# AdaLN attention and mixture of experts on one core: first group's q and k rows placed by matmuls instead of DRAM round trips

## The chip, the cores and the metric

The kernel runs on one core of one Trainium2 chip. The metric is the device time of one execution in microseconds (us). The engines are TensorE (PE, with its weight loads as PEld), VectorE (DVE), ScalarE (ACT), GpSimd (POOL) and SyncE (SP), which issues most DMAs. Each has its own instruction stream; they wait for each other on semaphores.

## What is computed

Two batches of 512 tokens of width 256, 32 query heads of width 8 on 8 key/value heads, then 8 experts of width 1024 with at most 128 tokens each:

```python
mod = (_silu(L0_c) @ L0_wmod).reshape(L0_c.shape[0], 6, 1, -1)
sa, ca, ga, sb, cb, gb = (mod[:, 0], mod[:, 1], mod[:, 2], mod[:, 3], mod[:, 4], mod[:, 5])
ga = (2 * (ga >= 0) - 1) * jnp.maximum(jnp.abs(ga), 0.25)
gb = (2 * (gb >= 0) - 1) * jnp.maximum(jnp.abs(gb), 0.25)
h = _layernorm(x, axis=-1) * (1 + ca) + sa
x = x + ga * attention(h)      # q, k, v with bias, rope, softmax(q k / sqrt(8)) v, Wo
h = _layernorm(x, axis=-1) * (1 + cb) + sb
x = x + gb * experts(h)        # top-1 gate, capacity 128, gelu(d w1) w2, scatter back
```

Rope turns each head's vector by the token's angle: `q * cos + rot_half(q) * sin`.

## The kernel before

**Layout.** A group is one key/value head of one batch with its four query heads: 16 groups (`NG`). A tile is 128 rows of k and q channels by 512 tokens; each batch has three tiles (rows 0 to 63 of tile 0 are all k heads, the rest of tile 0 are q heads 0 to 7, tile 1 has heads 8 to 23, tile 2, of 64 rows, heads 24 to 31). Tiles 0 to 2 are batch 0, tiles 3 to 5 batch 1.

**Words in two parts.** The scores are computed by fast one-pass matmuls on words of type fp32r. To keep accuracy each rotated word is split in a high and a low part, and the contraction of 8 channels is written out as 32 rows (every high/low combination of q and k). `qx` and `kx` hold these rows for four groups at a time (`SLOTS`), in two halves of the partitions (`BASE`); row 32 to 61 of each half are zero on one side (`ZERO_ROW`), and the last two (`SHIFT_ROW`) carry minus the row maximum against ones in `kx`.

**How rows get there.** `rope_split` (L738, DVE) makes the parts of tiles 0 and 1, the loop at L466 (POOL) those of tiles 2 to 5. A DMA writes the parts with their copies to `qx_scratch` and `kx_scratch` in DRAM, and `load_group` (L348, SP) reads a group's rows back into the slots. Group 0 goes this way too: L333 to L344 on SP.

**Start.** SP loads the inputs (L310 to L326). PE computes the shift and scale columns of the first modulation (L1009), DVE takes row statistics and normalises `x` (L720) after POOL's power (L447), PE transposes (`transpose_x`, L1015), DVE and ACT modulate into `hT`, PE projects (`project`, L1022), ACT adds the bias (L591), PE turns half of each head (`rotate`, L1038), DVE or POOL finish the rope. `keep_clock` are filler matmuls on the identity. The rest of the modulation is made as rows, batch by batch on two partitions (`mod_rows`, L1045), copied by ACT (`copy_rows`), and written to and read back from DRAM in the loop (L395, L398, L401); a transpose (L1211) makes columns of two of them.

**Maxima and the loop.** For each group, `max_scores` (L1096) computes scores of 128 queries against 512 keys for two heads at a time into one of two double banks, and DVE reduces them (`take_max`, L771), one of 8 reductions a group. PE is up to two pairs ahead, since a pair waits until the pair before the last was reduced. 14 pairs run ahead of the loop (8 of group 0, 6 of group 1); between them `second_batch` does pieces of batch 1's projections. Then `period(g)` runs 16 times in four steps `j`: exponent scores (`exp_scores`), ACT's exponentials (L648), maxima of a later group, and the product with the values (`values`, L1140).

**Order.** Each engine's order is written out by hand. Of PE's, what stands between start and loop is:

```python
            project(0)
            pe.wait_ge(mod_saved, 2)
            rotate(0)
            project(1)
            project_v(0)
            rotate(1)
            project(2)
            mod_rows(0)
            mod_rows(1)
            rotate(2)
            transpose_x(1)
```

with waits left out; then come the pairs of group 0 with a piece of `second_batch` after every second one.

## Time and profile before

| | us |
|---|---|
| median of 3 runs | 328.62 (328.26 to 330.14) |
| the profiled execution's own time | 328.26 |
| its span, first to last instruction | 326.5 |
| busy: PE / DVE / ACT / POOL | 303.2 / 229.2 / 165.5 / 98.1 |
| mean granted clock of PE | 0.974 of full speed |

All times behind are of the profiled execution, counted from the first instruction of its span. A view called the chain of waits follows the end of the program back: at each step to what released it, or to the instruction before it on its engine. "Busy" of PE is modelled from starts, so that it is no measure of how full the array is. A group of rows in the timeline has its start, its length, the engine, the line, the operation, and in brackets the idle time before it with what ended that.

### The profile page before, as it was taken

To read this page: it belongs to the slowest core of one execution; us is meant where nothing else is said; L and a number is where in the kernel's file an instruction comes from. 1 tells how busy PE (TensorE), PEld (TensorE's weight loads), DVE (VectorE), ACT (ScalarE), POOL (GpSimd) and SP (SyncE) were. 2 spreads that over 40 slices of the span, in tenths; PEclk is the share of its full clock that TensorE was granted. 3 is DMA by queue.
4 is the path that set the end of the run, shared out by engine and by line. 5 is a ranking of instruction groups with operands and counts; after the bars stand their busy time and mean duration, and the time that the engine had idled before them with its cause. 6 is when DMAs were issued, how large, how long until landed. Compare 5 with 4: busy or idle time off the path is not lost.

```text
span 326.5 us, 4736 instructions
## 1 busy us (share of the span) xinstructions
PE 303.2 (93%) x1743; PEld 160.0 (49%) x1743; DVE 229.2 (70%) x369; ACT 165.5 (51%) x320; POOL 98.1 (30%) x100
## 2 busy tenths in 40 slices
PE   7689887999999999999999999999987799999991
PEld 4342343333334334334343343345455599999990
DVE  6845889899999989999999899724657513223321
ACT  1013314678777887887878878874510022111110
POOL 6470769438995000000000000000005743222231
PEclk9799997899999999999999999999997999999997
DMA  7707625676445743354335422401204159000100
GB/s 225 270 11 231 189 68 149 242 259 183 141 129 185 217 145 81 135 179 139 93 129 179 142 82 89 132 2 47 84 0 162 58 143 318 30 31 32 32 29 27
DMA packets 25408, 40.95 MB, mean 125 GB/s; under 512 B 3429, under 2 KB 17029, under 8 KB 25258
## 3 DMA queue, kind: packets, MB, share of 16 engines
q1 hardware_dynamic: 23098, 33.70, 32.8%
q0 software_dynamic: 2288, 6.96, 6.6%
q8 instruction: 14, 0.23, 0.3%
q14 instruction: 8, 0.07, 0.1%
HBM read 30.28 MB, written 10.53 MB: 125 GB/s over the span
## 4 chain that ended last, share of the span: by engine, by line
PE 82%; DVE 12%; issue 2%; ACT 2%; POOL 1%; POOLq 0%; DVEq 0%; ACTq 0%
PE bank L1114 20%; PE bank L1140 18%; PE max_pair L1103 10%; PE max_pair L1365 9%; PE bank L1380 8%; DVE sb_negmax L774 5%; PE bank L1026 2%; PE max_pair L1161 1%; PE bank L1326 1%; DVE sb_probs L720 1%; PE bank L1034 1%; PE max_pair L1188 1%; PE max_pair L1147 1%; PE max_pair L997 1%; PE bank L1042 1%
## 5 line engine op out<-in xcount | busy, mean ns | idle before, releaser
L774 DVE TENSOR_REDUCE sb_negmax<-max_pair 128x2 f32<-128x1024 f32 x128 | 150.5, 1219 | 14.7 <-PE max_pair L1103 14.6
L648 ACT ACTIVATE sb_probs<-bank 128x512 f32<-128x512 f32 x256 | 134.0, 604 | 37.0 <-PE bank L1114 36.6
L1114 PE MATMUL bank<-sb_qx,sb_kx 64*128 64x512 f32 x256 | 88.6, 473 | 0.9 <-ACT sb_probs L648 0.9
L1114 PEld LDWEIGHTS bank<-sb_qx,sb_kx 64*128 64x128 f32 x256 | 36.0, 187 | 69.6 <-ACT sb_probs L648 62.4
L1140 PE MATMUL bank<-sb_probs,sb_vx 128*18 128x512 f32 x512 | 68.3, 605 | 0.5
L1103 PE MATMUL max_pair<-sb_kx,sb_qx 62*128 62x512 f32 x256 | 57.1, 437 | 2.7 <-DVE sb_negmax L774 2.6
L525 POOL TENSOR_TENSOR sb_rstd<-sb_rstd,sb_minus_half 128x4 f32<-128x4 f32 x2 | 2.1, 1028 | 142.1 <-DVE sb_rstd L715 142.1
L1103 PEld LDWEIGHTS max_pair<-sb_kx,sb_qx 62*128 62x128 f32 x256 | 25.1, 188 | 16.8 <-DVE sb_negmax L774 9.9
L676 ACT ACTIVATE sb_late<-max_pair 128x512 f32<-128x512 f32 x16 | 9.6, 597 | 41.1 <-PE max_pair L1365 41.1
L1365 PE MATMUL max_pair<-sb_attn,sb_experts 128*128 128x128 f32 x256 | 29.8, 275 | 0.6 <-DVE sb_attn L951 0.6
L1365 PEld LDWEIGHTS max_pair<-sb_attn,sb_experts 128*128 128x128 f32 x256 | 29.5, 192 | 1.0 <-issue 0.7
L1380 PE MATMUL bank<-sb_experts,sb_late 128*128 128x256 f32 x128 | 29.0, 379 | 0.0
L1380 PEld LDWEIGHTS bank<-sb_experts,sb_late 128*128 128x128 f32 x128 | 23.7, 190 | 2.9
L565 POOL DMA_INDIRECT out<-sb_o_sbuf,sb_token_of x8 | 8.1, 1008 | 36.3 <-DVE sb_token_of L956 24.2
L1140 PEld LDWEIGHTS bank<-sb_probs,sb_vx 128*18 128x18 f32 x512 | 8.8, 96 | 18.0 <-issue 9.0
L982 DVE TENSOR_TENSOR sb_o_sbuf<-bank,sb_late 128x256 f32<-128x256 f32 x8 | 3.4, 425 | 18.5 <-PE bank L1380 18.4
L997 PE MATMUL max_pair<-sb_ident 128*128 128x512 f32 x18 | 11.8, 774 | 3.4 <-DVE sb_rstd L715 1.8
L961 DVE COPY sb_attn<-bank 128x256 f32<-128x256 f32 x7 | 3.0, 425 | 15.6 <-PE bank L1343 15.6
L472 POOL TENSOR_TENSOR sb_experts<-sb_experts 64x512 f32<-64x512 f32 (+1 forms) x4 | 5.1, 1279 | 16.7 <-ACT sb_experts L597 9.2
L1026 PE MATMUL bank<-sb_attn,sb_experts 128*128 128x512 f32 (+1 forms) x20 | 9.7, 605 | 0.5 <-ACT sb_attn L582 0.5
L591 ACT ACTIVATE sb_experts<-bank,sb_bkq 128x512 f32<-128x512 f32 (+1 forms) x5 | 3.4, 686 | 13.0 <-PE bank L1026 13.0
L534 POOL DMA_INDIRECT routed_scratch<-sb_experts,sb_slot_i x8 | 8.8, 1096 | 4.1 <-issue 1.8
(169 smaller groups left out, 276.3 us busy)
## 6 DMA issues: line engine op xcount, KB each, us to landing
sb_experts<-w_in SPq DMA_DIRECT2D x16, 1024.0 KB, 5.5
sb_qx<-qx_scratch SPq DMA_DIRECT2D x32, 128.0 KB, 2.3
sb_kx<-kx_scratch SPq DMA_DIRECT2D x32, 64.0 KB, 2.1
qx_scratch<-sb_experts POOLq DMA_DIRECT2D x3, 512.0 KB, 5.1
routed_scratch<-sb_experts POOLq DMA_DIRECT2D x1, 1040.0 KB, 6.8
sb_probs<-routed_scratch SPq DMA_DIRECT2D x8, 130.0 KB, 2.5
sb_x<-x_in SPq DMA_DIRECT2D x2, 512.0 KB, 4.7
sb_experts<-wmod_in SPq DMA_DIRECT2D x1, 1024.0 KB, 8.1
```

The lines of the kernel that those rows point to most:

```text
L534: pool.indirect_dma_start(routed_dram[:, :], bass.IndirectOffsetOnAxis(ap=slot_i[:, t:t + 1], axis=0), h2x[:, t, :], None, bounds_check=E ...
L565: pool.indirect_dma_start(out[:, :], bass.IndirectOffsetOnAxis(ap=token_of[:, e:e + 1], axis=0), y_slots[:, e % 2, :], None, bounds_check= ...
L648: nc.scalar.activation(probs[:, j % 2, i, :], exp_bank[n % 3][:], ACT.Exp, scale=SCALE).then_inc(tile_taken, 1)
L676: nc.scalar.activation(gelu[:, e % 2, k * FT // 2:(k + 1) * FT // 2, :].rearrange("p f s -> p (f s)"), bank[2 * (e % 2) + k][:], ACT.Gelu_ ...
L774: nc.vector.tensor_reduce(negmax[:, g % 2, :, i, j], max_pair[n % 2][:], AX_X, ALU.max, negate=True).then_inc(slot_taken, 1)
L997: nc.tensor.matmul(bank[to][:, 0:blocks * P].rearrange("p (t q) -> p t q", t=blocks), ident[:], ident[:].unsqueeze(1).to_broadcast([P, blo ...
L1026: last = nc.tensor.matmul(bank[PROJ_BANK[n]][0:r, :], wkqv_sb[:, c, lo:lo + r], hT[:, c, b * T:(b + 1) * T], start=(c == 0), stop=(c == DC ...
L1103: last = nc.tensor.matmul(max_pair[n % 2][:, h, :], qx[rows_h, g % SLOTS, i, j * P:(j + 1) * P].bitcast(F32R), kx[rows_h, g % SLOTS, :].bi ...
L1114: nc.tensor.matmul(exp_bank[n % 3][:], kx[rows_h, g % SLOTS, j * P:(j + 1) * P].bitcast(F32R), qx[rows_h, g % SLOTS, i // HALVES, :].bitca ...
L1140: last = nc.tensor.matmul(o_bank[32 * i:32 * i + WIDE, :], vx[:, at:at + WIDE], probs[:, j % 2, i, :], start=(j == 0 and g % 2 == 0), stop ...
L1365: last = nc.tensor.matmul(bank[2 * (e % 2) + k][:, f * P:(f + 1) * P], w1_sb[e][:, c, f0:f0 + P], routedT[:, c, e * CAP:(e + 1) * CAP], st ...
L1380: last = nc.tensor.matmul(bank[4 + e % 2][:, 0:D], gelu[:, e % 2, f, :], w2_sb[e][:, f, :], start=(f == 0), stop=(f == FT - 1))
```

## The change

Group 0's q and k rows no longer pass through DRAM. POOL makes six 0/1 matrices (`place`: two for q pairs and one for k, each for the high and the low part) from the identity; PE multiplies the parts of tile 0 by them, which puts and repeats the rows in PSUM; DVE copies q pair 0, ACT copies k (adding 1.0 on the rows that were set by clears before) and q pair 1. Only tile 0 keeps its rope on DVE, tile 1 goes to POOL. The second batch is normalised on POOL. V goes through ACT and POOL. The later modulation is computed as columns by thin matmuls and written to DRAM word by word. `qx` except slot 0 is cleared once on POOL, ahead of the power. The clear of `o_bank` is gone. Of PE's order, most pieces that stood ahead of the first maxima stand between them now.

```diff
@@ PE, ahead of the maxima
             project(0)
+            project(1, [0])
             pe.wait_ge(mod_saved, 2)
             rotate(0)
-            project(1)
-            project_v(0)
-            rotate(1)
-            project(2)
-            pe.wait_ge(wmod_rest_in, 16)
-            mod_rows(0)
+            project(1, [1])
+            project(2, [0])
+            def place_rows(i, a):
+                return nc.tensor.matmul(bank[PLACE_BANK[i]][:], place[:, i, a, :].bitcast(F32R),
+                                        parts_0[:, a, :].bitcast(F32R), start=(a == 0), stop=(a == PARTS - 1))
+            pe.wait_ge(place_done, HALVES * PARTS * (PAIRS + 1))
             pe.wait_ge(rot_read, 1)
-            mod_rows(1)
-            rotate(2)
-            transpose_x(1)
+            for a in range(PARTS):
+                pe.wait_ge(split_by_dve, a + 1)
+                for i in (PAIRS, 0, 1):
+                    last = place_rows(i, a)
...
+            rotate(1)
+            pe.wait_ge(first_q_in, 1)
+            pe.wait_ge(first_k_in, 1)
             for n in range(TB):
                 for i in range(PAIRS):
                     max_scores(0, n, i)
-                second_batch(n)
+                    second_batch(PAIRS * n + i)
...
@@ PE, second_batch
                 if piece == 0:
+                    project(2, [1])
+                elif piece == 1:
+                    project_v(0)
+                elif piece == 2:
+                    rotate(2)
+                    pe.wait_ge(wmod_rest_in, 16)
+                    pe.wait_ge(rot_copied, 1)
+                    mod_columns()
+                elif piece == 3:
+                    pe.wait_ge(cols_saved, 4)
+                    transpose_x(1)
+                elif piece == 4:
                     pe.wait_ge(hT_by_act, 3)
-                    pe.wait_ge(vx_done, TB)
+                    pe.wait_ge(v_copied, 1)
                     project(3)
...
@@ PE, modulation
-            def mod_rows(half):
+            def mod_columns():
+                for m in range(4):
+                    for c in range(DC):
+                        col = (m * DC + c) * B
+                        for k in range(DC):
+                            last = nc.tensor.matmul(bank[MOD_BANK][:, col:col + B],
+                                                    wmod_sb[:, k, (m + 2) * D + c * P:(m + 2) * D + (c + 1) * P],
+                                                    silu[:, k, :], start=(k == 0), stop=(k == DC - 1))
...
@@ PE, late
-                    nc.tensor.transpose(bank[2][:, 0:2 * B * DC], cols_rows,
-                                        ident[0:2 * B * DC, 0:2 * B * DC]).then_inc(cols_done, 1)
@@ POOL, start
-            for h in range(HALVES):
-                nc.gpsimd.memset(kx[BASE[h] + ZERO_ROW:BASE[h] + SHIFT_ROW].rearrange("p a b -> p (a b)"),
-                                 0.0).then_inc(rows_clear, 1)
+            pool.wait_ge(place_clear, 1)
+            for a in range(PARTS):
+                for i in range(PAIRS + 1):
+                    for h in range(HALVES):
...
+                        nc.gpsimd.tensor_copy(to.bitcast(F32R), ident[:, lo:lo + HD].unsqueeze(2).to_broadcast(
+                            [P, HD, PARTS])).then_inc(place_done, 1)
+                        pool.wait_ge(place_done, n)
+            nc.gpsimd.memset(qx[:, 1:].rearrange("p a b c -> p (a b c)"), 0.0).then_inc(rows_clear, 1)
+            pool.wait_ge(rows_clear, 1)
             for b in range(B):
                 pool.wait_ge(var_done, b + 1)
                 nc.gpsimd.tensor_tensor(rstd[:, ts], rstd[:, ts], minus_half[:, ts],
                                         ALU.pow).then_inc(rstd_done, 1)
-                nc.gpsimd.memset(qx[BASE[b] + ZERO_ROW:BASE[b] + SHIFT_ROW].rearrange("p a b c -> p (a b c)"),
-                                 0.0).then_inc(rows_clear, 1)
+            for t in range(TB, NT):
+                nc.gpsimd.tensor_scalar(xn[:, t, :], xres[:, t, :], meanvar[:, t, 0:1], rstd[:, t:t + 1],
+                                        ALU.subtract, ALU.mult).then_inc(xn_by_pool, 1)
...
-            for n in range(2, 6):
+            for n in range(1, 6):
+                if n in (2, 4):
+                    save_v(n // 2 - 1)
@@ ACT
-            for n in range(3):
-                add_bias(n)
-            copy_rows(0)
-            copy_rows(1)
+            add_bias(0)
+            add_bias(1)
+            act.wait_ge(placed, 1)
...
+            nc.scalar.activation(kx[:, 0, :].bitcast(F32R), bank[PLACE_BANK[PAIRS]][:], ACT.Identity,
+                                 bias=k_ones).then_inc(first_k_in, 1)
+            act.wait_ge(placed, 3)
+            nc.scalar.copy(qx[:, 0, 1, :].bitcast(F32R), bank[PLACE_BANK[1]][:]).then_inc(first_k_in, 1)
+            copy_rotated(1)
+            add_bias(2)
+            copy_v(0)
             copy_rotated(2)
+            copy_columns()
             modulate(1, 0)
...
             add_bias(5)
+            copy_v(1)
             act.wait_ge(first_turned, 1)
@@ DVE
+            nc.vector.memset(place[:].rearrange("p a b c -> p (a b c)"), 0.0).then_inc(place_clear, 1)
+            link(nc.vector.memset(k_ones, 0.0))
+            for h in range(HALVES):
+                link(nc.vector.memset(k_ones[BASE[h] + ZERO_ROW:BASE[h] + BROWS], 1.0))
...
-            rope_split(0)
-            rope_split(1)
-            normalise(1, xn, rstd_done, xn_done)
-            save_v(0)
+            rope_split()
+            nc.vector.tensor_copy(qx[:, 0, 0, :].bitcast(F32R), bank[PLACE_BANK[0]][:]).then_inc(first_q_in, 1)
...
-                if n == TB:
-                    save_v(1)
-            nc.vector.memset(o_bank[:], 0.0).then_inc(o_clear, 1)
@@ SP
-                if a == PARTS - 1:
-                    sp.dma_start(q_rows(0, 0, G), q_parts(0, 0, G)).then_inc(q0_written, 16)
                 sp.dma_start(k_rows(0)[:, a], copies(tile_parts[0][0:Q_ROW, a, :])).then_inc(kx_written, 16)
-            sp.wait_ge(q0_written, 16)
-            for h in range(HALVES):
-                sp.dma_start(qx[BASE[h]:BASE[h] + ROWS, 0, :, :],
-                             qx_dram[0:G].rearrange("(i h) r t -> h r i t", h=HALVES)[h]).then_inc(qk_in[0], 16)
-            sp.wait_ge(kx_written, 16 * PARTS)
-            for h in range(HALVES):
-                sp.dma_start(kx[BASE[h]:BASE[h] + ROWS, 0, :], kx_dram[0]).then_inc(qk_in[0], 16)
...
-            sp.dma_start(mod_dram.rearrange("m b d -> b m d"),
-                         mod_pair.rearrange("b (m d) -> b m d", m=4)).then_inc(mod_written, 16)
+            sp.dma_start(mod_dram.rearrange("m b (c p) -> p (m b c)", p=P),
+                         mod_cols.rearrange("p m b c -> p (m b c)"),
+                         allow_slow_non_contiguous=True).then_inc(mod_written, 16)
```

How this moves instructions shows best in the order of PE. From the first projection (L1026) to the first maxima (L1103) stood, before:

```order
L1026 MATMUL bank<-sb_attn,sb_experts 128x512 x2
L1042 MATMUL bank<-sb_experts 128x512
L1026 MATMUL bank<-sb_attn,sb_experts 128x512 x2
L1034 MATMUL bank<-sb_experts,sb_attn 128x64 x8
L1042 MATMUL max_pair<-sb_experts 128x512
L1026 MATMUL max_pair<-sb_attn,sb_experts 64x512 x2
L1048 MATMUL max_pair<-sb_experts,sb_silu 2x512 x2
L1048 MATMUL bank<-sb_experts,sb_silu 2x512 x2
L1042 MATMUL max_pair<-sb_experts 64x512
L1019 MATMUL bank<-sb_ident,sb_probs 128x128 x8
L1103 MATMUL max_pair<-sb_kx,sb_qx 128x512 x4
```

and stand now, where L1044 is the projection, L1061 the turn, L1091 the placing, L1144 the maxima and L1053 V:

```order
L1044 MATMUL bank<-sb_attn,sb_experts 128x512 x3
L1061 MATMUL bank<-sb_experts 128x512
L1044 MATMUL bank<-sb_attn,sb_experts 128x512
L1044 MATMUL bank<-sb_attn,sb_experts 64x512
L1091 MATMUL max_pair<-sb_parts_53,sb_place 128x512 x2
L1091 MATMUL bank<-sb_parts_53,sb_place 128x512
L1091 MATMUL max_pair<-sb_parts_53,sb_place 128x512 x2
L1091 MATMUL bank<-sb_parts_53,sb_place 128x512
L1061 MATMUL bank<-sb_experts 128x512
L1144 MATMUL max_pair<-sb_kx,sb_qx 128x512 x2
L1044 MATMUL bank<-sb_attn,sb_experts 64x512
L1144 MATMUL max_pair<-sb_kx,sb_qx 128x512 x2
```

V of batch 0, half of projection 2, the modulation, the third turn and the second batch's transposes have moved behind the first pair; six placing matmuls and the turn of tile 1 stand directly ahead of it.

Behind the sixth pair, still on PE, stood before (L1120 turns the maxima of group 0):

```order
L1042 MATMUL bank<-sb_experts 128x512
L1103 MATMUL max_pair<-sb_kx,sb_qx 128x512 x4
L1026 MATMUL bank<-sb_attn,sb_experts 64x512 x2
L1103 MATMUL max_pair<-sb_kx,sb_qx 128x512 x2
L1120 MATMUL bank<-sb_ident,sb_negparts 32x128
L1042 MATMUL bank<-sb_experts 128x512
L1103 MATMUL max_pair<-sb_kx,sb_qx 128x512 x2
L1034 MATMUL bank<-sb_experts,sb_attn 128x64 x8
L1103 MATMUL max_pair<-sb_kx,sb_qx 128x512 x2
L1042 MATMUL bank<-sb_experts 64x512
L1103 MATMUL max_pair<-sb_kx,sb_qx 128x512 x6
```

while the following come after the second pair now (L1070 is the modulation in columns, L1037 the transposes of the second batch):

```order
L1053 MATMUL bank<-sb_experts,sb_attn 128x64 x8
L1144 MATMUL max_pair<-sb_kx,sb_qx 128x512 x2
L1061 MATMUL bank<-sb_experts 64x512
L1070 MATMUL bank<-sb_silu,sb_experts 128x2 x16
L1144 MATMUL max_pair<-sb_kx,sb_qx 128x512 x2
L1037 MATMUL bank<-sb_ident,sb_probs 128x128 x8
L1144 MATMUL max_pair<-sb_kx,sb_qx 128x512 x2
L1044 MATMUL bank<-sb_attn,sb_experts 128x512 x2
L1144 MATMUL max_pair<-sb_kx,sb_qx 128x512 x2
L1044 MATMUL bank<-sb_attn,sb_experts 128x512 x2
L1144 MATMUL max_pair<-sb_kx,sb_qx 128x512 x2
L1061 MATMUL bank<-sb_experts 128x512
```

Each of the first ten pairs is now followed by a piece of other work. Projections 3 and 4 come three and two pairs later than they did, V of batch 1 and the turn of tile 5 one pair earlier, so that turn 5 now stands ahead of the eleventh pair.

On POOL, from the identity to the second batch's power, stood before:

```order
L435 AFFINE_SELECT sb_ident<-sb_ident 128x128
L437 MEMSET sb_minus_half 128x8
L441 MEMSET sb_kx 30x2048 [waits consts,pool_step]
L441 MEMSET sb_kx 30x2048 [waits rows_clear]
L447 TENSOR_TENSOR sb_rstd<-sb_rstd,sb_minus_half 128x4 [waits var_done,rows_clear]
L450 MEMSET sb_qx 30x4096 [waits rstd_done]
L447 TENSOR_TENSOR sb_rstd<-sb_rstd,sb_minus_half 128x4 [waits var_done,rows_clear]
L450 MEMSET sb_qx 30x4096 [waits rstd_done]
```

and stand now, where L443 are the copies into the 0/1 matrices and L446 is the clear of `qx`:

```order
L429 AFFINE_SELECT sb_ident<-sb_ident 128x128
L431 MEMSET sb_minus_half 128x8
L443 CAST sb_place<-sb_ident 128x16 [waits place_clear,ident_done,pool_step]
L443 CAST sb_place<-sb_ident 128x16 [waits place_done] x3
L443 CAST sb_place<-sb_ident 128x8x2 [waits place_done] x2
L443 CAST sb_place<-sb_ident 128x16 [waits place_done] x4
L443 CAST sb_place<-sb_ident 128x8x2 [waits place_done] x2
L446 MEMSET sb_qx 128x3072 [waits place_done]
L451 TENSOR_TENSOR sb_rstd<-sb_rstd,sb_minus_half 128x4 [waits var_done,rows_clear]
L451 TENSOR_TENSOR sb_rstd<-sb_rstd,sb_minus_half 128x4 [waits var_done,rstd_done]
L455 TENSOR_SCALAR sb_probs<-sb_x,sb_meanvar,sb_rstd 128x256 [waits rstd_done]
L455 TENSOR_SCALAR sb_probs<-sb_x,sb_meanvar,sb_rstd 128x256 x3
```

The clears of `qx` have moved from behind each power to ahead of the first, and the twelve chained copies ahead of that.

## Rows read from the trace of the kernel before

**Rows 1.** Windows: length, busy (count) of PE, PEld, DVE, ACT, POOL; clock, DMA share, GB/s.

```profile
20.00:30.00 10.00, 10.00 (x36) 3.99 (x34) 7.65 (x18) 1.94 (x3) 2.79 (x5) 1.00 0.43 122
...
50.00:60.00 10.00, 8.34 (x32) 3.19 (x32) 9.53 (x10) 4.35 (x9) 7.65 (x9) 0.67 0.52 154
```

**Rows 2.** Chain of waits, 0 to 62 us: start, length, what ended last.

```profile
12.36 2.29 PE max_pair L1019 x8
14.65 2.34 PE max_pair L997 x4
16.99 1.73 PE bank L1026 x4
...
26.90 1.81 PE max_pair L1048 x4
...
36.26 1.91 PE bank L1026 x4
...
48.15 0.43 PE max_pair L1103 x2
48.58 1.00 PE bank L1042 x2
```

**Rows 3.** Timeline, start-up: start, length, engine, line, operation.

```profile
1.34 1.76 DVE L693 MEMSET sb_kx<- 128x2048 f32 x1 [0.40 <-issue]
...
3.23 3.65 POOL L441 MEMSET sb_kx<- 30x2048 f32 x2 [1.62 <-DVE sb_kx L693]
...
4.60 0.45 DVE L699 TENSOR_SCALAR sb_c_exp<-sb_c_exp 128x4 f32<-128x4 f32 x1
...
7.54 1.05 POOL L447 TENSOR_TENSOR sb_rstd<-sb_rstd,sb_minus_half 128x4 f32<-128x4 f32 x1 [0.67 <-DVE sb_rstd L715]
...
8.63 4.64 DVE L720 TENSOR_SCALAR sb_probs<-sb_x,sb_meanvar,sb_rstd 128x256 f32<-128x256 f32 x4 [1.23 <-POOL sb_rstd L447]
8.65 3.50 POOL L450 MEMSET sb_qx<- 30x4096 f32 x1
```

**Rows 4.** Timeline, projection and turn of tile 0.

```profile
6.49 1.92 PE L1009 MATMUL bank<-sb_silu,sb_experts 128*128 128x2 f32 x16
...
19.58 1.10 PE L1042 MATMUL bank<-sb_experts 128*128 128x512 f32 x2 [0.87 <-ACT sb_experts L591]
...
22.69 0.69 DVE L752 TENSOR_TENSOR sb_experts<-sb_experts 128x512 f32<-128x512 f32 x1
```

**Rows 5.** Timeline: first and eleventh pair of maximum scores, DVE beside them.

```profile
32.38 0.73 PE L1103 MATMUL max_pair<-sb_kx,sb_qx 62*128 62x512 f32 x4
...
48.08 0.50 PE L1103 MATMUL max_pair<-sb_kx,sb_qx 62*128 62x512 f32 x2
...
48.72 4.82 DVE L774 TENSOR_REDUCE sb_negmax<-max_pair 128x2 f32<-128x1024 f32 x4
...
53.65 0.48 DVE L815 MEMSET bank<- 128x512 f32 x1
```

**Rows 6.** Groups on POOL: busy and mean ns, then idle before.

```profile
L496 POOL TENSOR_SCALAR sb_experts<-sb_experts 128x512 f32<-128x512 f32 x2 | 3.0, 1506 | 0.2
...
L541 POOL TENSOR_SCALAR sb_probs<-sb_slot_no,sb_g_one 128x128 f32<-128x128 f32 x4 | 2.5, 615 | 0.3
L475 POOL CAST sb_experts<-sb_experts 64x512 fp32r<-64x512 f32 (+1 forms) x4 | 2.4, 606 | 0.3
```

**Rows 7.** Timeline: modulation through DRAM, shift of period 2, its first scores.

```profile
61.84 0.38 SPq L395 DMA_DIRECT2D mod_scratch<-sb_experts  x1
...
66.39 0.35 SPq L398 DMA_DIRECT2D sb_mod_rows<-mod_scratch  x1
...
70.87 1.27 SPq L359 DMA_DIRECT2D sb_qx<-sb_shift_rows  x2
...
75.67 0.50 PE L1114 MATMUL bank<-sb_qx,sb_kx 64*128 64x512 f32 x2
```

**Rows 8.** DMA issues: KB each and median us to landing.

```profile
sb_cT<-c_t_in SPq DMA_DIRECT2D x1, 2.0 KB, 1.9
```

224 lines of the change are left out of this document (114 added, 110 removed).

## The prediction

> **What bounds the kernel now.** I read four views, in this order. The page's slices of the span show TensorE (PE) at nine tenths or more through the whole attention loop; from about 60 us to the end the change leaves PE's order as it was, save one small transpose. So everything is decided before the loop, and there I read windows of 10 us. From 20 to 30 us PE is busy all the time at full clock, while VectorE (DVE) is at 7.65; from 50 to 60 us PE has gaps and the granted clock is 0.67 [rows 1]. Then the chain of waits: up to 17 us it passes through DVE's stalled normalisation and PE's transposes and filler at half speed, then through PE alone [rows 2]. Last, the timeline: when the first scores for the maxima run, when the last ones do, and what the start-up does on GpSimd (POOL) and DVE [rows 3 to 5]. What the reader is to see: the first maxima start at 32.38, but the loop's start is set by the end of a stretch of PE work, not by its beginning. DVE's reductions must come out of that stretch one after another, 1.2 us each; the eleventh starts at 48.72 [rows 5], and from there to the loop the order is the same before and after. I therefore take the start of the eleventh reduction as the measuring point, and add what changes behind it.
>
> **1. The start up to the first projection: 2.6 us earlier.** DVE first clears 768 words for the 0/1 matrices: by the 1.76 us of 2048 words [rows 3] that is 0.66, and three tiny memsets make it 1.0. The step behind its clears, L699 before, would be ready at 4.60 + 1.0 = 5.6. POOL waits for the cleared tile (about 2.05), then makes 12 chained copies of 128x16 words, then clears 3072 words. The clear is 3.50 x 3072/4096 = 2.63. The trace has no such small copy. Bounds: 0.10 as for a POOL memset of one word, against 0.61 for the cast of 128x512 [rows 6]. At 16 words it is nearest to the low end; I take 0.13 and 0.06 between two. So 12 x 0.19 = 2.3, and the clear ends near 7.1. Before, L699, four words, took 0.45 us and ended when POOL's first memset did (3.23 + half of 3.65), and the first normalisation took 3.7 us, until POOL's 3.50 us clear was over [rows 2, 3]. So L699's successor waits to 7.1. From its end (5.05) to the end of POOL's power (8.59) it was 3.55, which gives 10.65. The normalisation now meets no clear: its first tile is there near 11.0, the fourth at 12.1, the eight transposes end at 12.65 and no longer run at half clock (2.29 before). Two filler matmuls at 0.43 a pass take 1.73 instead of 2.34: the first projection starts at 14.4, not 16.99 [rows 2]. The sum's first term is -2.6. Had POOL no clear in the way at all it would be -3.2.
> The Trainium skill (SBUF — State Buffer, "Who interferes with whom") says that a VectorE operation with two SBUF inputs is also held by a GpSimd one that reads SBUF. No row here shows that, since POOL only wrote beside L744 to L752. By that page the sum and the subtraction of the next step would wait as the cast does, some 0.45 each on average, and the kernel would end at 328.6; with the cast alone held, at 327.7.
>
> **2. From the projection to the first maxima.** The projection and half of the next one cover the bias (2.59 from projection to turn before, [rows 4]), so the turn starts at +2.6. From its start to the end of the low part is 22.69 + 0.69 - 19.58 = 3.8. Now POOL normalises the second batch here: four tensor_scalars of 128x256, by the 0.62 of 128 words and 1.51 of 512 [rows 6] some 0.9 each, from 16.5 to 20, each able to hold up a DVE operation until it ends, as the clears did. Bounds: 0, and two whole ones, 1.8. I take a little over the middle, 1.1, since three operations of the split run in that time and at its end the cast and the low part follow each other. The six placing matmuls come in two threes; after the low part one three (0.7) and the turn of tile 1 (1.0) follow, beside the copies to q and k. First maxima at 14.4 + 2.6 + 3.8 + 1.1 + 1.8 = 23.7, against 32.38: 8.7 us earlier. Two round trips through DRAM are gone, but PE was never idle for them.
>
> **3. What PE must still do between the first and the eleventh maximum.** Everything that stood ahead of the maxima now stands among them. In the order shown, with prices from [rows 2, 4]: ten pairs of scores 4.4 (0.43 to 0.44 each); half of projection 2, 0.95; V of batch 0, 1.93; turn 2, 0.95; the modulation as 32 thin passes, 2 x 1.8 = 3.6 by L1009 (1.92 less the last one's tail), where the row form cost 1.81 + 1.72 = 3.5; eight transposes 1.1; projections 3, 4 and 5, 3 x 1.9 = 5.7; turns 3, 4 and 5, 2.9; the turned maxima 0.25; V of batch 1, 1.93. That is 23.7. Two new waits: the transposes need ScalarE's copies of the columns (four small ones, 0.2 to 0.3 each, 0.5 beyond the pair between), and projection 3 needs the modulated second batch, 0.85 more. Together 25.05. The eleventh pair is at 23.7 + 25.05 = 48.75, against 48.08 [rows 5]; its reduction starts 0.5 later, 49.2, against 48.72. The second term of the sum is therefore **+0.5 instead of -8.7**: before, 31.1 us passed from the first projection to that pair; now 34.3, which are 1.5 for the placing matmuls, turn 5, which stood behind the pair, and the waits of steps 2 and 3. They eat the 2.6.
>
> **4. Behind the measuring point.** DVE's clear of o_bank goes: 0.48 [rows 5], of which I credit 0.25, since the half clock there lets PE end last. The transpose of the modulation columns late in the kernel goes: 0.15. POOL has one more tile (6 us of work) and the V sums; its last rope tile lands near 76 instead of 72, and group 8, the first to need it, is loaded five loop periods of 10.9 us after the loop's start. The load of the first shift is issued after the copy of V on ScalarE: about 48.3 to 49.8, needed at 52; cover 0.5 us. Clearing k's rows, the DVE rope of tile 1 and the V sums on DVE had PE beside them: nothing.
> Sum: -2.6 + 3.1 - 0.25 - 0.15 = +0.1 on the profiled execution's own 328.26; I forecast **328.4**, no change. The median of the runs before is 328.62, 0.36 higher, and the same step may lie on either side.
>
> **5. The scattered write.** The modulation now goes to DRAM as 2048 single words. Before, that write was issued at 61.84 and the read behind it at 66.39; the shift of period 2 was issued at 70.87 to 72.14 and its scores ran at 75.67 [rows 7]. SP's queue can be later by about 3 us. Words of 8 bytes, 256 of them, landed in 1.9 us [rows 8], of which the fixed part is unknown: at most 0.12 us for 16 on each of 16 engines, so 128 on each add 0 to 15 us. I take 1 to 3, nothing on the path. The Trainium skill (DMA: Bandwidth & Descriptors, "Rules for kernel authors") says against this change that a non-contiguous last dimension becomes one descriptor per element and should be rearranged.
>
> **The rivals.**
> A, faster: the clock does not fall at 53.3. It fell after a stretch with gaps (8.34 of 10 us busy from 50 on, the granted 0.67 being a mean of both levels, 2.4 and 1.2 GHz), and the scores, exponentials' matmuls and values behind it took up to twice as long [rows 1]. The stretch is there after the change too, but PE is dense until 48.75. Prize: three pairs at 0.35, eight value passes 0.86, five scores at 0.2, about 2.3 with DVE's share off: 326.1. Chance 0.20.
> B, faster: the moved work finds room beside DVE. If the splits do not wait, the copies are faster and the sparse tail begins earlier, part of the 8.7 survives. DVE alone needs 14 x 1.2 = 16.8 against 20.6 now, so up to 3.8: 324.6. PE's sum speaks against it. Chance 0.11.
> C, slower: POOL's start. If a small copy costs as the cast of 512 words does, 0.67 with its wait, 12 of them are 8.0, the clear ends at 12.8 and the power at 13.8; PE has then been idle long enough for the half clock, the projection starts at about 18.3 and the kernel ends 3.8 later: 332.2. It decides once copies and clear end after 9.5, that is above 0.4 a copy. For it speaks that each waits for the one before. Chance 0.10.
> D, slower: the scattered write. Above 3 us more it holds the shift of period 2 and PE's loop, one for one; at 6 us more, +3: 331.4. By the page's rule, taken as the cause of a delay that long, it is this rival. Chance 0.09.
> E: the change doesn't do what it says, and the first maxima still start after 30 because another wait (ScalarE's copy of k behind the bias of tile 1, the clears) comes last. Then PE's work behind them makes it 335. Chance 0.02.
>
> **How the numbers follow.** The forecast's own case has 0.48. Its sizes (1.1 for the stalls between 0 and 1.8, PE's sum to 1, the clock in the first 10 us, the 0.25) make 326.8 to 330.2; 0.42 of it lies within 0.5% (1.6 us, about what a measurement of this kernel can tell from no change), 0.02 below and 0.04 above. Faster: 0.20 + 0.11 + 0.02 = 0.33. Slower: 0.04 + 0.10 + 0.09 + 0.02 = 0.25. Same: 0.42. The range takes in A and D and leaves out most of B and C: 325.4 to 331.6.
>
> **What would show it.** Right: projection near 14.4; first pair near 23.7, its reduction behind it; PE with hardly a gap from there to 48; eleventh reduction at 49.2 within 1 us; no wait on the write of the columns beyond SP. Each step wrong: normalisation still above 1 us for a tile or POOL's clear over after 8 (step 1); the split over 3.8 by other than 1.1 (step 2); PE idle in the 30s (step 3); granted clock 1.00 from 50 to 60 (A); PE waiting near 75 for the shift (D). The forecast is wrong as a whole if the eleventh reduction starts before 47 or after 51.

## The result, and the profile after

The changed kernel takes **343.35 us** (median of 4 runs, 342.9 to 344.05) against 328.81 (4 runs, 328.26 to 330.14): ratio 1.043, 95% interval 1.040 to 1.046, so 14.5 us slower. The forecast was 328.4 with a range to 331.6: wrong, and outside the range. The executions of either kernel lie within 1.9 us of each other here, so the difference is far beyond their noise. The profiled execution took 344.05, its span is 341.9 (326.5 before), its mean granted clock 0.936 (0.974 before).

Six landmarks split the difference of the two spans, 15.4 us. "Pair" is the two matmuls of one `max_scores`, of which PE runs 14 ahead of the loop. "First score product" is the first matmul for the exponentials, "saved output" ScalarE's copies of the eight pairs of groups.

| us from the start | before | after | change up to here |
|---|---|---|---|
| first projection | 16.83 | 16.73 | -0.1 |
| first pair of maxima | 32.38 | 25.53 | -6.9 |
| eleventh pair | 48.08 | 55.48 | +7.4 |
| first score product | 51.7 | 58.9 | +7.2 |
| first saved output | 79.3 | 95.6 | +16.3 |
| last saved output | 237.9 | 253.3 | +15.5 |

So there are two losses: 14.3 us between the first and the eleventh pair (6.9 gained turn into 7.4 lost), and 9.0 between the first score product and the first saved output. Behind them 0.8 comes back and nothing more is lost.

The first loss, in windows of the changed kernel (columns as in [rows 1]; the first and the last of these rows answer to it):

```profile
20.00:30.00 10.00, 9.54 (x39) 4.71 (x38) 6.33 (x9) 3.49 (x6) 8.22 (x10) 1.00 0.39 98
30.00:35.00 5.00, 5.00 (x27) 4.24 (x25) 1.10 (x1) 0.58 (x1) 3.16 (x4) 0.69 0.30 111
35.00:45.00 10.00, 9.79 (x28) 5.53 (x28) 2.58 (x3) 2.88 (x8) 6.92 (x10) 0.50 0.30 111
45.00:50.00 5.00, 5.00 (x13) 1.77 (x14) 3.26 (x3) 1.27 (x2) 1.15 (x2) 0.95 0.48 105
50.00:60.00 10.00, 8.27 (x39) 4.19 (x37) 7.16 (x9) 2.84 (x6) 9.32 (x14) 0.96 0.31 72
```

The reader is to see that PE is busy for 9.8 us of ten from 35 to 45, as intended, but at a granted clock of 0.50, that is 1.2 GHz instead of 2.4. Finer windows show the moment:

```profile
30.00:31.00 1.00, 1.00 (x4) 0.24 (x3) 1.00 (x1) 0.13 (x1) 0.93 (x2) 1.00 0.09 21
31.00:32.00 1.00, 1.00 (x11) 1.00 (x10) 0.10 (x1) 0.45 (x1) 0.92 (x2) 0.93 0.25 72
32.00:33.00 1.00, 1.00 (x6) 1.00 (x6) 0.00 (x0) 0.00 (x0) 0.68 (x2) 0.50 0.34 131
```

It falls within the modulation's thin passes (the 32 matmuls of L1070, from 30.8, each with 128x128 weights and only 2 columns), without the profile showing PE idle. Eleven of them start in the microsecond from 31, six in the one from 32. The changed kernel's chain of waits (start, length, what ended last) tells both losses:

```profile
16.89 2.58 PE bank L1044 x6
...
30.83 5.94 PE bank L1070 x32
...
37.49 1.06 PE bank L1037 x4
...
40.32 3.78 PE bank L1044 x4
...
55.55 0.45 PE max_pair L1144 x2
56.02 3.50 DVE sb_negmax L799 x3
...
67.20 0.98 SPq L351
68.23 0.41 SPq L386
68.69 14.48 DMA mod_scratch<-sb_experts
83.18 0.34 SPq L394
...
85.47 0.60 SPq L351
86.12 4.22 DMA sb_qx<-sb_shift_rows
90.38 0.79 PE bank L1155
```

The thin passes take 5.9 us where the forecast had 3.6. Behind them projection 3 takes 3.78 instead of 1.91 [rows 2]. The eleventh reduction is the first of the three that start at 56.02 (48.72 in [rows 5]). Then the second loss: the scattered write is issued at 68.69, 0.46 behind a load of 1024 KB (L386), and lands 14.5 us later. SyncE (SP) waits for it before it reads the rows, so the loads of group 4 and the shift of group 2 behind it in SP's order come at 83.6 and 85.5 (70.87 in [rows 7]), and PE, which had its scores at 75.67 in [rows 7], stands still. In PE's timeline (idle time before the row in brackets):

```profile
90.38 0.79 PE L1155 MATMUL bank<-sb_qx,sb_kx 64*128 64x512 f32 x1 [7.47 <-DMA sb_qx<-sb_shift_rows]
```

The start-up, timeline of the changed kernel, answering to [rows 3]:

```profile
1.07 0.70 DVE L727 MEMSET sb_place<- 128x768 f32 x1
...
1.60 4.29 PE L1013 MATMUL max_pair<-sb_ident 128*128 128x512 f32 x6 [1.60 <-POOL sb_ident L429]
...
1.94 3.07 POOL L443 CAST sb_place<-sb_ident 128x16 fp32r<-128x16 f32 x12 [0.34 <-DVE sb_place L727]
...
5.07 2.66 POOL L446 MEMSET sb_qx<- 128x3072 f32 x1
...
5.78 1.97 DVE L737 TENSOR_SCALAR sb_c_exp<-sb_c_exp 128x4 f32<-128x4 f32 x1
...
8.21 3.58 PE L1025 MATMUL bank<-sb_silu,sb_experts 128*128 128x2 f32 x16 [2.32 <-DVE sb_silu L739]
...
10.24 1.05 POOL L451 TENSOR_TENSOR sb_rstd<-sb_rstd,sb_minus_half 128x4 f32<-128x4 f32 x1 [2.52 <-DVE sb_rstd L753]
11.33 1.38 DVE L758 TENSOR_SCALAR sb_probs<-sb_x,sb_meanvar,sb_rstd 128x256 f32<-128x256 f32 x4 [1.24 <-POOL sb_rstd L451]
```

The four scalings take 1.38 instead of 4.64, as intended. But DVE's step on four words (L737) is held until POOL's clear ends, the silu comes at 8.16 instead of 5.46, PE waits 2.3 us for it, and its first modulation runs at half clock (3.58 for 16 passes, 1.92 in [rows 4]).

### The profile page after: what moved, and what is told of

It is laid out like the page before. It is cut to its first block, busy times and chain, and to the rows that moved or that the text cites. A ratio compares the mean times of both kernels' runs of the same rounds, so it can differ in the third digit from the quotient of the medians.

```text
span 341.9 us, 4810 instructions
## 1 busy us (share of the span) xinstructions
PE 314.3 (92%) x1772; PEld 170.6 (50%) x1772; DVE 221.6 (65%) x355; ACT 167.4 (49%) x327; POOL 105.8 (31%) x127
## 2 busy tenths in 40 slices
DMA packets 27110, 40.29 MB, mean 118 GB/s; under 512 B 5403, under 2 KB 18987, under 8 KB 26960
## 4 chain that ended last, share of the span: by engine, by line
PE 81%; DMA 5%; DVE 5%; POOL 2%; issue 2%; SPq 1%; ACT 1%; POOLq 0%; DVEq 0%; ACTq 0%
PE bank L1155 19%; PE bank L1181 17%; PE max_pair L1144 10%; PE max_pair L1401 8%; PE bank L1416 8%; DMA mod_scratch<-sb_experts 4%; PE bank L1044 3%; PE bank L1070 2%; PE bank L1061 2%; PE max_pair L1013 1%; DMA sb_qx<-sb_shift_rows 1%; PE max_pair L1188 1%; PE max_pair L1202 1%; PE bank L1362 1%; POOL routed_scratch L551 1%
## 5 line engine op out<-in xcount | busy, mean ns | idle before, releaser
L799 DVE TENSOR_REDUCE sb_negmax<-max_pair 128x2 f32<-128x1024 f32 x128 | 150.9, 1220 | 37.5 <-PE max_pair L1144 37.5
L1155 PE MATMUL bank<-sb_qx,sb_kx 64*128 64x512 f32 x256 | 90.6, 481 | 8.4 <-DMA sb_qx<-sb_shift_rows 7.5
L1155 PEld LDWEIGHTS bank<-sb_qx,sb_kx 64*128 64x128 f32 x256 | 36.8, 190 | 78.8 <-ACT sb_probs L682 61.3
L1181 PE MATMUL bank<-sb_probs,sb_vx 128*18 128x512 f32 x512 | 69.3, 613 | 0.4
L1144 PE MATMUL max_pair<-sb_kx,sb_qx 62*128 62x512 f32 x256 | 60.4, 453 | 2.1 <-DVE sb_negmax L799 2.1
L1144 PEld LDWEIGHTS max_pair<-sb_kx,sb_qx 62*128 62x128 f32 x256 | 26.6, 194 | 16.2 <-issue 5.8
L1044 PE MATMUL bank<-sb_attn,sb_experts 128*128 128x512 f32 (+1 forms) x24 | 13.9, 703 | 0.2 <-ACT sb_attn L599 0.2
L977 DVE COPY sb_attn<-bank 128x256 f32<-128x256 f32 x7 | 3.0, 425 | 14.4 <-PE bank L1379 14.4
L608 ACT ACTIVATE sb_experts<-bank,sb_bkq 128x512 f32<-128x512 f32 (+1 forms) x6 | 4.1, 686 | 13.5 <-PE bank L1044 13.5
L572 POOL DMA_INDIRECT sb_vx<-x_scratch,sb_token_of x8 | 8.3, 1032 | 6.0 <-DVE sb_token_of L972 3.9
```

The costliest lines, as they stand in the source:

```text
L572: pool.indirect_dma_start(x1_slots[:, e % 2, :], None, x1_dram[:, :], bass.IndirectOffsetOnAxis(ap=token_of[:, e:e + 1], axis=0), bounds_c ...
L799: nc.vector.tensor_reduce(negmax[:, g % 2, :, i, j], max_pair[n % 2][:], AX_X, ALU.max, negate=True).then_inc(slot_taken, 1)
L1044: last = nc.tensor.matmul(bank[PROJ_BANK[n]][0:r, :], wkqv_sb[:, c, lo:lo + r], hT[:, c, b * T:(b + 1) * T], start=(c == 0), stop=(c == DC ...
L1144: last = nc.tensor.matmul(max_pair[n % 2][:, h, :], qx[rows_h, g % SLOTS, i, j * P:(j + 1) * P].bitcast(F32R), kx[rows_h, g % SLOTS, :].bi ...
L1155: nc.tensor.matmul(exp_bank[n % 3][:], kx[rows_h, g % SLOTS, j * P:(j + 1) * P].bitcast(F32R), qx[rows_h, g % SLOTS, i // HALVES, :].bitca ...
L1181: last = nc.tensor.matmul(o_bank[32 * i:32 * i + WIDE, :], vx[:, at:at + WIDE], probs[:, j % 2, i, :], start=(j == 0 and g % 2 == 0), stop ...
```

## The experiments

Two theories went in. Theory 1: the modulation in columns is the whole loss, through its write and through the clock that its thin products cost. The rival: the loss lies in the start-up, the placing, and the pairs woven between the products. Times are medians; ratios are to the kernel before, run on the same chip beside each edit (medians 329.05 to 329.72).

**Four single edits of the changed kernel.** e1_rows puts the modulation back in rows:

```diff
-                    mod_columns()
+                    mod_rows(0)
+                    mod_rows(1)
...
-            sp.dma_start(mod_dram.rearrange("m b (c p) -> p (m b c)", p=P),
-                         mod_cols.rearrange("p m b c -> p (m b c)"),
-                         allow_slow_non_contiguous=True).then_inc(mod_written, 16)
+            sp.dma_start(mod_dram.rearrange("m b d -> b m d"),
+                         mod_pair.rearrange("b (m d) -> b m d", m=4)).then_inc(mod_written, 16)
```

> The changed kernel with the second modulation in rows again: four wide products into two rows of banks 5 and 4, three copies by ScalarE, one write of contiguous rows, the column form by the late transpose as before; placing, clears and the one rope tile stay changed. Theory 1 (the loss of 14.5 us is the modulation in columns: its 16 narrow products run at half clock and take others with them, about 6 us, and its scattered write holds the third group's shift, about 8 us): 343.3 falls by 13 to 15, to 328.5 to 330.5, and the write's wait on SyncE is under 5 us. Rival (the loss lies in the start-up and in the pairs woven between the products, whatever form the modulation has): it stays above 338.

Measured: 329.04, ratio 1.001 (0.998 to 1.004). All else of the change together is worth nothing, within 0.4%. The write's wait, by SP's waits (total, times, longest; 13.9 in the changed kernel):

```profile
SPq L396 <- DMA mod_scratch<-sb_experts: 4.2, 1, 4.2
```

e2_write_early moves one statement:

```diff
             load_group(2, 2)
+            sp.wait_ge(cols_saved, 5)
+            sp.dma_start(mod_dram.rearrange("m b (c p) -> p (m b c)", p=P),
+                         mod_cols.rearrange("p m b c -> p (m b c)"),
+                         allow_slow_non_contiguous=True).then_inc(mod_written, 16)
             sp.wait_ge(first_shift, 1)
...
             period(0)
-            sp.wait_ge(cols_saved, 5)
-            sp.dma_start(mod_dram.rearrange("m b (c p) -> p (m b c)", p=P),
-                         mod_cols.rearrange("p m b c -> p (m b c)"),
-                         allow_slow_non_contiguous=True).then_inc(mod_written, 16)
             sp.wait_ge(mod_written, 16)
```

> The changed kernel with one thing moved: the scattered write is issued about 30 us earlier, behind the loads of group 2, while the wait for it and the read of the rows stay where they are. Theory 1: SyncE then doesn't wait at the read of the rows, the idle 7.5 us of TensorE before the third group and the half clock behind it go, and the time falls by 7.5 to 11, to 332.5 to 336; if the write's transfers now stand before the first shift's in the queues, up to 3 us of it come back. Rival (the third group's shift waits for something else, the loads of group 4 or the copy of the maxima): within 1 us of 343.3.

Measured: 333.89, ratio 1.017 (1.012 to 1.023), 9.5 less than the changed kernel. In SP's timeline the write is issued at 39.56 and the read no longer waits:

```profile
39.56 0.43 SPq L363 DMA_DIRECT2D mod_scratch<-sb_experts  x1
...
65.28 0.40 SPq L390 DMA_DIRECT2D sb_experts<-w_in  x1
65.73 0.61 SPq L394 DMA_DIRECT2D sb_mod_rows<-mod_scratch  x1
```

From first score product to first saved output it takes 27.2 (27.6 before, 36.7 after). The second loss is the write's wait, shown. Not all that this execution gains is the write's: its eleventh pair already comes 2.7 earlier (52.79 against 55.48), because the clock fell later, at 34.9, when the thin passes were nearly over. The write itself lands after 11.9 here, with no large load ahead of it, and not after 14.5.

e3_wide streams 64 columns through each weight instead of 2:

```diff
-                        col = (m * DC + c) * B
+                        col = (m * DC + c) * 64
...
-                                                    silu[:, k, :], start=(k == 0), stop=(k == DC - 1))
+                                                    silu[:, k, :].unsqueeze(1).to_broadcast([P, 64 // B, B]),
+                                                    start=(k == 0), stop=(k == DC - 1))
```

> The changed kernel with the 16 modulation products 64 columns wide instead of 2 (the same vectors 32 times over; ScalarE reads the first two of each). More arithmetic, the same weights loaded. Theory 1 (what costs is the clock that falls to 0.5 during narrow products): the granted clock stays at 1.0 from 31 to 45, the 16 products take 3.5 to 4.5 us instead of 6.0, the projections behind them 1.9 instead of 3.8, the eleventh pair comes 5 to 7 us earlier, and the total is 336 to 339. Rival (the products' own loading of weights costs 6 us at any clock, and the clock falls for another reason): the clock still falls near 32, the total is 343 or some tenths more.

Measured: 340.3, ratio 1.033 (1.028 to 1.038), 3.0 less; the total is above what was expected, the mechanism is there. Its windows, and its passes of L1070 (duration min/median/max in ns):

```profile
30.00:35.00 5.00, 5.00 (x36) 3.83 (x34) 1.15 (x1) 0.95 (x5) 3.21 (x4) 1.00 0.31 107
35.00:45.00 10.00, 9.17 (x32) 3.72 (x30) 6.20 (x6) 3.68 (x8) 6.87 (x10) 1.00 0.33 113
```

```profile
L1070 PE MATMUL bank<-sb_silu,sb_experts x32: 275/275/323, 30.8 to 34.3; 128*128 128x64 f32 x32
```

In the changed kernel they were

```profile
L1070 PE MATMUL bank<-sb_silu,sb_experts x32: 251/353/354, 30.8 to 36.4; 128*128 128x2 f32 x32
```

Thirty-two times the columns in 3.79 us instead of 6.0, and no fall of the clock up to 50. The eleventh pair starts at 50.08 (55.48). The write still stands in the way, and is dearer here: issued 63.0, 16.08 in the chain against 14.48. Of the 5.4 that the eleventh pair gains, 0.9 go between first score product and first saved output (37.5 against 36.7), where the write stands, and 1.5 in the loop behind (159.3 against 157.8); what takes these 1.5 isn't shown.

e4_filler:

```diff
-            keep_clock(3)
+            keep_clock(6)
```

> The changed kernel with six filler products instead of three ahead of the first modulation, so that TensorE doesn't stand idle from 5.9 to 8.2. Theory 1 for the start-up (that idle time lets the granted clock fall to 0.5 from 8 to 14.4): the first modulation's products take 1.9 instead of 3.6, the first projection starts at about 15.0 instead of 16.7, and the total falls by 1 to 2, to 341.5 to 342.5. Rival (the first projection waits for the chain of statistics, power and normalisation alone): it starts at 16.5 or later, total within 0.5 of 343.3.

Measured: 342.82, ratio 1.040 (1.035 to 1.046). Windows of 8 to 16 us, of this kernel and of the changed one:

```profile
8.00:12.00 4.00, 4.00 (x23) 2.79 (x22) 2.69 (x13) 0.00 (x0) 1.05 (x1) 1.00 1.05 391
12.00:16.00 4.00, 4.00 (x17) 2.08 (x15) 3.52 (x15) 0.78 (x1) 0.00 (x0) 1.00 0.56 184
```

```profile
8.00:12.00 4.00, 3.79 (x17) 3.79 (x18) 2.70 (x13) 0.00 (x0) 1.05 (x1) 0.50 1.01 356
12.00:16.00 4.00, 4.00 (x13) 2.38 (x13) 2.18 (x8) 0.72 (x1) 0.00 (x0) 0.65 0.61 205
```

The first projection starts at 15.09 (16.73): the idle time did cost 1.6 there. The total gives back only 0.5, which the two intervals (1.035 to 1.046 here, 1.040 to 1.046 for the change) don't tell from nothing. In the profiled execution the eleventh pair gains 3.1 us (the clock, down from 31.1 here, is back at 41.3 instead of 45.5), the first saved output 2.4, the last one 1.3, and what takes the rest in the loop isn't shown.

**Both mendings at once, and the columns alone.**

e6_early_wide is e2's and e3's edit together.

> The changed kernel with both mendings at once and the modulation still in columns: products 64 columns wide, and the scattered write issued behind the loads of group 2. Alone, the early write gave 9.5 us and the width 3.0 us. Theory 1 (write and clock are the whole loss, and apart from them the change is worth nothing; the width gave only 3.0 because the time won was spent on a write that took 16.1 instead of 14.5 us): the granted clock stays at 1.0 from 31 to 50, the first score product comes near 53.6, SyncE doesn't wait at the read of the rows, total 328.5 to 330.5. Rival (the two overlap: the early write's transfers, 2048 small ones, slow the loads and shifts that are under way once the pairs are no longer late): 331.5 or more.

Measured: 331.12, ratio 1.007 (1.004 to 1.011). Between what theory and rival gave: 2.8 less than with the early write alone, 2.1 more than with rows. First score product at 53.4 and first saved output at 79.9 are as good as in e1_rows (53.7, 80.9); the 1.3 us by which its span is longer come behind (loop 159.3 against 157.8, tail 89.1 against 88.3). Why is open.

b3_columns gives the kernel before the columns alone:

```diff
-            mod_rows(0)
+            mod_columns()
             pe.wait_ge(rot_read, 1)
-            mod_rows(1)
```

(with ScalarE's column copies and the scattered write of the change, and without the late transpose.)

> The kernel before with one part of the change alone: the second modulation in columns (16 narrow products in the place of the four wide ones, into one bank, the scattered write, no late transpose). Theory 1: the write costs its 9.5 us here too, and the narrow products 0 to 5, as far as the clock falls and as far as the wait for the first group's rows (until 32.4) hides it: 338.5 to 343.5. Rival (the columns only cost that much because the change put them between the pairs): 329 to 334.

Measured: 340.4, ratio 1.035 (1.030 to 1.040): 11.1 of the 14.5 us. First score product 53.7 (51.7), from there to the first saved output 36.9 (27.6): 2.1 ahead of the loop, which I put down to the clock, and 9.3 through the write (SP waits 14.3 for it). Its clock too falls within the thin passes, which run from 26.9 to 31.5 here:

```profile
28.00:30.00 2.00, 2.00 (x18) 2.00 (x18) 1.64 (x8) 0.00 (x0) 0.00 (x0) 0.89 0.59 163
30.00:32.00 2.00, 2.00 (x8) 1.67 (x9) 0.00 (x0) 0.46 (x5) 0.00 (x0) 0.50 0.61 140
32.00:35.00 3.00, 3.00 (x10) 1.56 (x8) 0.00 (x0) 1.25 (x3) 0.84 (x1) 0.50 0.99 351
```

**What the start-up is worth.** b2_clear_late, of the kernel before:

```diff
                 pool.wait_ge(rstd_done, b + 1)
+            for b in range(B):
                 nc.gpsimd.memset(qx[BASE[b] + ZERO_ROW:BASE[b] + SHIFT_ROW].rearrange("p a b c -> p (a b c)"),
```

> The kernel before with GpSimd's two clears of the query rows behind both powers instead of one behind each, so that none runs beside VectorE's normalisation of the first batch. The stall was 3.3 us (4.64 beside the clear, 1.38 without). If the start-up bounds: the four scalings take about 1.4, the first projection starts at 12.9 to 13.7 instead of 17.0, and the total falls by 2.5 to 4, to 325 to 326.5. Rivals: the two clears (7 us, from about 14 to 21) now hold VectorE's rope operations instead, and 1 to 3 us come back; or the granted clock falls early in another place and takes the gain: 328 to 329.

Measured: 325.63, ratio 0.990 (0.985 to 0.995). The scalings take 1.38, the first projection starts at 12.38, earlier than expected. The clears now lie beside DVE's rope; of its ten operations the two casts were held (1.58 and 0.92 instead of 0.43), the sums and products were not:

```profile
17.06 0.69 DVE L750 TENSOR_TENSOR sb_experts<-sb_experts 128x512 f32<-128x512 f32 x1
17.79 1.58 DVE L751 CAST sb_experts<-sb_experts 128x512 fp32r<-128x512 f32 x1
19.40 0.69 DVE L753 TENSOR_TENSOR sb_experts<-sb_experts 128x512 f32<-128x512 f32 x1
```

e5_rows_late is e1_rows with the same idea:

```diff
-            nc.gpsimd.memset(qx[:, 1:].rearrange("p a b c -> p (a b c)"), 0.0).then_inc(rows_clear, 1)
-            pool.wait_ge(rows_clear, 1)
             for b in range(B):
...
                 pool.wait_ge(rstd_done, b + 1)
+            nc.gpsimd.memset(qx[:, 1:].rearrange("p a b c -> p (a b c)"), 0.0).then_inc(rows_clear, 1)
+            pool.wait_ge(rows_clear, 1)
```

> The changed kernel with modulation in rows (329.0) and GpSimd's one clear behind both powers instead of ahead of them, so that VectorE's step before the silu isn't held for 2 us and the power isn't late. Theory 1 for the start-up (the sum that the prediction made, less the clear): statistics end near 7.5, power near 8.7, the first projection starts at 13.0 to 14.5 instead of 17.3, the first pair near 22 instead of 25.8, and TensorE's work between first projection and eleventh pair (33 us) moves up whole: total 325.5 to 327. Rival (what is won in the start-up is lost where VectorE's chain of maxima or the clock bounds): within 1 us of 329.

Measured: 327.28, ratio 0.993 (0.989 to 0.997), 0.3 above the expected range. The first projection starts at 14.76, the first pair at 23.39, and L742 takes 0.17 instead of 1.97. From first projection to first score product: 36.5 here and 36.4 in e1_rows, against 34.9 in b2_clear_late and 34.8 before. What is left of the changed form thus costs 1.6 us there, twice the same; how much of it is the placing products wasn't separated.

**Can both be beaten?** c0_before_fill, c1_clear_fill and c2_rows_fill add one edit to the kernel before, to b2_clear_late and to e5_rows_late; c3_short_fill is c1 with `blocks=1`:

```diff
                     max_scores(1, n, i)
+                    if n > 0:
+                        pe.wait_ge(first_shift, 1)
+                        keep_clock(1, to=7, blocks=2)
```

> The kernel before with four small filler products (256 columns, about 0.43 us each, into the bank of the first group's turned maxima, which is free by then) between the last four pairs of group 1's maxima, where TensorE waits 0.4 to 0.8 us a pair for VectorE; nothing else changed. Rival A of the prediction named a clock that falls at 53.3 as worth 2.3 us. If it is the idle time between these pairs that makes the clock fall: granted clock 1.0 from 50 to 60 instead of 0.67, first values earlier by 2 to 3, total 326.5 to 327.5. Rival: the clock falls all the same, a little later (the pairs behind these wait too), and the time is 328.5 to 330.

Measured: 329.68, ratio 1.002 (0.998 to 1.005). No gain. In the profiled execution the clock stands at 0.97 from 50 to 60, falls behind that (0.64 from 60 to 64), and the pair behind a filler starts 0.63 after it. But it was the longest of its ten (333.02), so that its times aren't compared, and why the median doesn't move isn't shown.

> The kernel before with both: the clears behind both powers (325.6 alone) and the four fillers between the last pairs of group 1's maxima. If both theories hold and add: 322.5 to 324, the fastest of all; if the clock falls elsewhere: 325 to 326.

Measured: 325.89, ratio 0.988 (0.983 to 0.992), the same as without fillers. It lies in the range named for a clock that falls elsewhere, yet the clock does hold, in windows of this kernel and of b2_clear_late:

```profile
50.00:60.00 10.00, 9.17 (x56) 3.56 (x55) 9.70 (x11) 7.66 (x16) 5.65 (x6) 1.00 0.55 195
```

```profile
50.00:60.00 10.00, 9.98 (x42) 4.05 (x40) 8.27 (x9) 6.01 (x12) 5.65 (x6) 0.61 0.51 175
```

but the first score product is 1.7 later (48.9 against 47.2) for a first saved output 1.3 earlier (74.1 against 75.4), and of these 1.3 the loop and what follows it give 0.6 back in the two profiled executions (spans 323.3 and 324.0).

> The changed kernel with modulation in rows, the clear behind both powers (327.3 so far) and the same four fillers. If placing by products costs what it takes on TensorE (its six products and the waits among them, about 2, against the trip through DRAM that other products had covered), it stays 1 to 2 behind the run of the kernel before with the same two mendings: 324 to 326.

Measured: 325.87, ratio 0.991 (0.988 to 0.994): level with c1, not 1 to 2 behind. Its first saved output is 2.8 later (76.9 against 74.1), its loop 2.0 shorter (158.3 against 160.3). Most of what the changed form costs ahead of the loop comes back in it; why is open.

> The kernel before with the clears behind both powers and the same four fillers at half their width (128 columns). At 256 columns they held the clock at 1.0 but each put 0.70 us between two pairs where TensorE had 0.4 to 0.8 us to spare only at two of them: the first score product came 1.7 later than without (48.9 against 47.2), the first saved output 1.3 earlier. If the clock still holds with half the width: first score product near 47.8, first saved output near 73, total 324.3 to 325.3. If it falls again: 325.5 to 326.5, as without fillers.

Measured: 324.46, ratio 0.986 (0.982 to 0.990), with the clock at 1.00 from 40 to 60 and the first score product at 48.2. The first saved output, 74.1, is 1.1 later than expected and no earlier than in c1_clear_fill; what this execution gains over that one lies in its loop (158.9 against 160.3). The nine executions lie in two groups: five of 323.2 to 324.5 with a mean granted clock of 0.986 to 0.992, four of 327.2 to 328.3 with 0.969 to 0.981. It is the fastest median of the study and beats both kernels; over the clears alone (0.985 to 0.995) the gain isn't sure.

## Why the prediction was wrong

By medians: the changed kernel 343.35; write issued early 333.89 (-9.5); products wide as well 331.12 (-2.8); rows instead of columns 329.04 (-2.1); before 329.05. That the columns are the whole loss is shown by e1_rows and, on the other kernel, for most of it by b3_columns. The first two parts are shown by taking them away; where the last 2.1 come from is open.

**Step 1 (first projection at 14.4): measured 16.73.** The stall that was to go went. Two things failed. The small casts took 0.256 each, 3.07 together, against 2.3 (the value 0.19 had been picked between two bounds, with no row for it), and the power ended 0.64 later than summed. And the step saw that L699's successor would wait for the clear, but not who waits for the silu behind it: PE, whose filler ended at 5.9. That idle time cost the clock and 1.6 us (e4_filler, 15.09). Rival C had this mechanism, a PE idle into half clock because POOL's start is late, but with 0.4 a copy as the point where it decides; it decided at 0.256. With the clear out of the way (e5_rows_late) the power waited for the statistics alone, so the casts cost nothing.

**Step 2 (9.3 from projection to first pair): measured 8.8, right.** The stalls were smaller than 1.1: two DVE operations with both inputs in SBUF (L785, L788) took 0.89 and 0.93 instead of 0.69 beside POOL's scalings, the cast 0.43. A third such operation, L781, took 0.69 beside the same scalings; in e5_rows_late the two took 0.69 and the cast 0.67 instead. By the Trainium skill (SBUF — State Buffer, "Who interferes with whom") GpSimd's reads contend with a DVE operation with two SBUF inputs and its writes don't. The traces agree in part: never longer beside clears (0.69 in b2_clear_late), beside scalings sometimes, by 0.2 each and not the 0.45 weighed. The prediction's "POOL only wrote beside L744 to L752" is a misreading: in the kernel before, POOL's L455 read SBUF from 21.71 to 22.35, beside L749, which took 0.69.

**Step 3 (25.05 from first to eleventh pair): measured 29.95. This is the first step that failed.** The sum of PE's work was right: 24.6 in e1_rows (25.82 to 50.42) and 24.5 in e3_wide (25.58 to 50.08). What failed is the price of the 32 thin passes "3.6 by L1009", and with it the silent price of all work behind them: full clock. The eleventh reduction came at 56.02, not 49.2. L1009 is a short group that ran at full clock throughout. A group twice as long made the clock fall at 31.9, and it stayed down to 45.5; e3_wide shows that the 2 columns are the reason. Whether the narrow work ahead (V of batch 0, 64 columns) or the length of the group matters too, no run separates. Its own stretch grew by 2.4, projections 3 and 4, the transposes and the pairs by the rest. "PE with hardly a gap from there to 48" came true and meant nothing, since busy isn't clock.

That the gain of the early first pair is spent before the loop held, too: in e1_rows the first pair comes 6.6 earlier and the first score product 2.0 later, at an equal total.

**Step 4 (-0.4 behind the measuring point)** is within what the loops differ by anyway (157.5 to 160.3 from first to last saved output, over all runs); neither shown nor excluded.

**Step 5 ("I take 1 to 3, nothing on the path"): measured 14.5, and 9.5 on the path. This is the second step that failed.** The bounds were right, 0 to 15. From 256 words in 1.9 us [rows 8] at most 0.12 us for each of 16 on an engine; 2048 words, 128 on each, in 14.5 is 0.113. The upper bound was nearly the price, and no row stood for the value taken. That the two agree so closely is in part chance: issued early, with no 1024 KB load ahead, the same write took 11.9 and 11.1 (e2_write_early, e6_early_wide), 0.09 a word; with such a load 0.4 to 1.2 us ahead it took 14.5 to 16.1 in the others. Rival D, with 0.09, was the right mechanism: beyond SP's slack of about 3 us the write holds the shift one for one. By it, 10 us more of wait (13.9 against 4.2) make 7; PE stood still for 7.5, and the granted clock was 0.50 around the end of that stop (86.5 to 96.7; no such fall in e2_write_early, which has no stop), which I take for the rest of the 9.5. The rule of the Trainium skill named against the change (DMA: Bandwidth & Descriptors, "Rules for kernel authors": a non-contiguous last dimension is one descriptor for each element) agrees with the trace: 5403 DMA packets under 512 bytes, against 3349 in e1_rows, 2054 more for 2048 words.

**Rival A** (no clock fall at 53): in the changed kernel the clock stood at 0.96 from 50 to 60, but fell at 59 instead. Moving the gap moved the fall. Where fillers held the clock (c1_clear_fill) the prize of 2.3 didn't come. **Rival B** asked for splits that don't wait; they waited less than taken, but PE's work between the pairs took its full 24.6 even in e1_rows. **Rival E** is out, with the first pair at 25.53.

## What to carry to other kernels

A PE that is busy all the time isn't safe from half clock: where matmuls load 128x128 weights for a few columns, price them, and the work behind them, at both levels of the clock (it stayed down for 6.8 to 13.6 us in the four kernels where it fell so), or turn the product round so that the vectors are the weights (8 passes of 512 columns at full clock in 3.6 us). Write to DRAM along its last dimension: where the rows of a trace bound a scattered transfer from 0 to 15 us, put the top of the bound into the sum until a row says otherwise, and look what stands ahead of it and behind its wait in the queue. And when an operation is seen to be held, follow it to the last engine that waits for its result.
